# Attention and experts: a values' projection moved behind two groups of scores, and one-hots spread over more units

## The edit

In the experts' VectorE code, the one-hots of an expert are no longer built all in units 0 and 1 of the expert before it. The code and the first two pieces are built one expert earlier, in units 4 (code), 5 and 6 (one piece each); the other two pieces stay in units 0 and 1, one each. The first expert of a stage still builds all of the second's. In attention's TensorE code, the first piece of a chunk stays where it was except in a block's first chunk, where it comes behind the third group of scores and the last turned group.

```diff
@@ ffn_experts, vector @@
                     if u == UE - 1 and not final:
                         x_low(e + 1, 1 - q, i + 1 + q)
-                    if u == 0 and not final:
-                        fd.code(dve, e + 1, e)
-                    if u < 2 and not final:
-                        fd.onehot(dve, e + 1, e, 2 * u)
-                        fd.onehot(dve, e + 1, e, 2 * u + 1)
+                    if first(e):
+                        if u == 0:
+                            fd.code(dve, 1, 0)
+                        if u < 2:
+                            fd.onehot(dve, 1, 0, 2 * u)
+                            fd.onehot(dve, 1, 0, 2 * u + 1)
+                    elif u < 2 and not final:
+                        fd.onehot(dve, e + 1, e, 2 + u)
                     if u == 4 and not final:
                         index(e + 1, 1 - q)
+                    if u >= 4 and u < UE - 1 and not last:
+                        if u == 4:
+                            fd.code(dve, e + 2, e + 1)
+                        else:
+                            fd.onehot(dve, e + 2, e + 1, u - 5)
                     n = e * UE + u
                     hid.product(dve, n + N0, u)
@@ attention, tensor, chunk @@
-                piece(0)
+                if j:
+                    piece(0)
                 if far:
                     scores(n + 2, b2, j2, b2 % 2, 2)
                 scores_turned(n, j, s, 3)
+                if not j:
+                    piece(0)
                 if far:
                     scores(n + 2, b2, j2, b2 % 2, 3)
                 products(n, b, j, s, 0)
```

## What the kernel has to compute

```python
def ffn(x):                      # x = layernorm(x)
    scores = softmax(x @ gate_w.T).T
    topk_weight, topk_idx = top_k(scores, C)          # C = 512 tokens for each of 16 experts
    xg = x[topk_idx]
    h = gelu(einsum('ecd,eid->eci', xg, Wg)) * einsum('ecd,eid->eci', xg, Wu)
    eo = einsum('eci,edi->ecd', h, Wd) * topk_weight[..., None]
    out = zeros_like(x).at[topk_idx.reshape(-1)].add(eo.reshape(-1, d))
    return out + gelu(x @ Sg.T) * (x @ Su.T) @ Sd.T

def attention(x):                # x = layernorm(x); 32 chunks of 128 tokens, 16 heads of 16
    q, k, v = proj(wq, bq), proj(wk, bk), proj(wv, bv)
    intra = softmax(q @ k.T * scale) @ v               # inside a chunk
    inter = softmax(causal(q @ mean_k.T * scale)) @ mean_v   # over the chunks' means
    return (intra + inter) @ wo.T + bo

x = x + 0.5 * ffn(norm(x)); x = x + attention(norm(x)); x = x + 0.5 * ffn(norm(x))
```

## Baseline

| | before |
|---|---|
| median of 3 runs | 2024.38 us (2023.27 to 2026.79) |
| profiled execution, own time | 2019.49 us |
| its span | 2017.5 us |
| TensorE matmul busy | 1898.4 us (94%) |
| VectorE busy | 1467.2 us (73%) |
| ScalarE busy | 777.7 us (39%) |
| GpSimd busy | 456.2 us (23%) |
| granted TensorE clock, mean | 0.986 |

### Profiler output for the unedited kernel

How to read it: one execution, slowest core, us unless ns; L and a number is a source line. 1 busy time by engine, 2 the same in 40 slices (tenths; PEclk the granted TensorE clock), 3 DMA queues, 4 the chain that set the end, 5 groups by cost and what they waited for, 6 DMA issues and landing times. The chain is left out here.

```text
span 2017.5 us, 35702 instructions
## 1 busy us (share of the span) xinstructions
PE 1898.4 (94%) x12391; PEld 1659.3 (82%) x12391; DVE 1467.2 (73%) x2966; ACT 777.7 (39%) x1358; POOL 456.2 (23%) x353
## 2 busy tenths in 40 slices
PE   7999999999999996799999996999999999999996
PEld 4888888888888884699998984788888888888885
DVE  6776778777787773777877656686777877778773
ACT  7334333333333332344444335433333333333331
POOL 0001223323333233111111100001133332332322
PEclk9999999999999998899999998999999999999998
DMA  8323444434444432845444405523344444443431
GB/s 277 79 43 71 122 122 105 131 108 118 118 109 121 114 88 71 186 127 140 134 128 117 117 29 188 152 32 74 101 120 126 105 128 110 118 118 107 121 108 21
DMA packets 154381, 227.07 MB, mean 113 GB/s; under 512 B 23972, under 2 KB 102308, under 8 KB 154020
## 3 DMA queue, kind: packets, MB, share of 16 engines
q1 hardware_dynamic: 120676, 182.43, 30.2%
q0 software_dynamic: 33024, 43.01, 12.4%
q10 hardware_dynamic: 576, 0.26, 0.1%
HBM read 170.07 MB, written 63.44 MB: 116 GB/s over the span
## 5 line engine op out<-in xcount | busy, mean ns | idle before, releaser
L125 PE MATMUL f_bank<-f_xth,f_w_part 128*128 128x512 f32 x2560 | 860.6, 397 | 0.0
L125 PEld LDWEIGHTS f_bank<-f_w_part,f_h_part 128*128 128x128 f32 x3840 | 500.4, 189 | 75.8 <-DVE f_h_part L384 38.9
L125 PEld LDWEIGHTS f_bank<-f_xth,f_w_part 128*128 128x128 f32 x2560 | 481.3, 188 | 98.3
L125 PE MATMUL f_bank<-f_w_part,f_h_part 128*128 128x256 f32 x3840 | 518.8, 285 | 32.2 <-DVE f_h_part L384 28.2
L125 PE MATMUL f_bank<-f_xtl,f_w_part 128*128 128x512 f32 x1280 | 503.5, 393 | 0.0
L361 ACT ACTIVATE f_x_or_hidden<-f_bank 128x512 f32<-128x512 f32 x320 | 192.2, 600 | 664.5 <-PE f_bank L125 664.4
L368 DVE TENSOR_TENSOR f_x_or_hidden<-f_x_or_hidden,f_bank 128x512 f32<-128x512 f32 x320 | 218.9, 684 | 253.9 <-ACT f_x_or_hidden L361 152.5
L125 PEld LDWEIGHTS f_bank<-f_xtl,f_w_part 128*128 128x128 f32 x1280 | 240.7, 188 | 37.5
L949 DVE TENSOR_TENSOR f_w_part<-f_w_raw,f_w_part 128x768 fp32r<-128x768 f32 x248 | 235.8, 952 | 18.2 <-ACT f_w_part L907 18.1
L384 DVE TENSOR_TENSOR f_h_part<-f_x_or_hidden,f_h_part 128x512 fp32r<-128x512 f32 x320 | 221.4, 692 | 29.8 <-ACT f_h_part L377 12.6
L907 ACT ACTIVATE f_w_part<-f_w_raw 128x768 fp32r<-128x768 f32 x248 | 209.1, 844 | 0.0
(11 more groups left out here) (209 smaller groups left out, 1847.2 us busy)
## 6 DMA issues: line engine op xcount, KB each, us to landing
f_w_raw<-in_expert_w SPq DMA_DIRECT2D x248, 384.0 KB, 3.1
at_k_stack<-k_rows SPq DMA_DIRECT2D x189, 64.0 KB, 2.4
at_q_stack<-q_rows SPq DMA_DIRECT2D x21, 512.0 KB, 7.5
q_rows<-at_q_part SPq DMA_DIRECT2D x32, 256.0 KB, 2.6
k_rows<-at_k_part SPq DMA_DIRECT2D x32, 256.0 KB, 8.5
table<-f_xn_or_y SPq DMA_DIRECT2D x8, 512.0 KB, 5.0
table<-f_gathered SPq DMA_DIRECT2D x8, 512.0 KB, 4.4
x_after_ffn<-f_xn_or_y POOLq DMA_DIRECT2D x8, 512.0 KB, 6.1
```

What stands on the lines that cost most here:

```text
L125: ins = pe.matmul(out, lhs[a], rhs[b], start=first and n == 0, stop=last and n == 2, skip_group_check=True)
```

## A guess before measuring

The prediction took TensorE to bound both expert stages and nearly all of attention. Its sum was 2024.4 - 26 (experts) + 5 (attention) = 2003.4 us; it forecast 2003.5 us, range 1998 to 2012.

## Timing with the edit

The kernel now needs 0.7% less time.

| | before | after |
|---|---|---|
| median (runs) | 2024.1 us (4) | 2010.22 us (4; 2009.41 to 2011.75) |
| ratio after / before | | 0.993, 95% interval 0.9913 to 0.9947 |
| span of the profiled execution | 2017.5 us | 2007.4 us |
| its own time | 2019.49 us | 2009.41 us |
| granted TensorE clock, mean | 0.986 | 0.980 |

The kernel is 13.9 us faster, inside the forecast range, but 6.7 us slower than the forecast of 2003.5 us. The profiled execution of the kernel before, at 2019.49 us, was faster than the four timed runs beside it (2023.27 to 2026.79 us), so the two spans differ by only 10.1 us.

A forecast was written before the change was run, and what follows sets the result against it.

The forecast's parts named there:

- The experts: 28 times 0.93 us, 26 us saved: Experts: removing TensorE's unit 1 wait saves 0.93 us in each of 14 experts in two stages, 26 us in all.
- spare time of some 0.4 us in unit 1: Experts' unit 1: with one one-hot fewer, the low part ends near 532.2, some 0.4 us before it is wanted.
- The strongest way to the other side: Experts: one-hots in units 5 and 6 move a 1 us wait there; no gain, about 2029 us; slower 0.05.
- Attention: products about 0.8 us later in six blocks: Attention, six blocks: scores now ahead of the first values' projection await the first maximum, so products start about 0.8 us later.
- 6 times 0.8 is 5 us lost: Attention: the later start of products in six blocks costs 5 us in all, with nothing seen to give it back.
- Why the wait is there: Attention, six blocks: scores need the first maximum, which VectorE runs after the key sums, until about 888.87.

## Looking back

### Why the prediction was right, and where its sum was off

The main cause of the outcome: spreading the one-hots took 28 waits of TensorE out of the experts, worth 26.4 us in the trace (13.1 and 13.3 us in the two stages); with this half alone the kernel took 1996.42 us against 2023.54. Moving the values' projection gave about half of that back: alone it made the kernel 12.8 us slower (2036.33 us).

- **The experts: 28 times 0.93 us, 26 us saved.** Right in mechanism and size. It was read from one stall: the start against the usual pitch (0.85 us), plus a slower restart (0.08). The forecast spare time of some 0.4 us in unit 1 was 0.42 us. Units 4 to 6, which took the moved work, made TensorE wait for no hidden part in the ten experts from 255 to 625 us.
- **The strongest way to the other side**, that the wait would move to later units, did not happen: the 28 waits are gone and no new one stands in the experts.
- **Attention: products about 0.8 us later in six blocks.** Right as a wait. TensorE's gap at the head of a block grew from 0.88 to 1.74 us, and the head by 0.86 us, 5.2 us in six.
- **"6 times 0.8 is 5 us lost": the term that was mis-sized.** Attention's half costs about 13 us: 12.8 us alone, 13.8 us on top of the experts' half. The prediction took the gap for lost time alone and left out what a longer gap does to the work behind it. Behind a gap of 1.74 us the granted clock was at its lower level (1.2 GHz) for a part of three of the six heads, and twelve matmuls that take 1.63 us took 2.73 us in one and 1.95 and 1.96 us in the other two, where the clock fell later; each such head lost another 1.55 us or so, 4.7 us in the profiled execution. With six matmuls that nobody reads put in the gap, the waits for the maximum ended as late as before, the clock stayed at 2.4 GHz in all six heads and the time fell from 2010.22 to 2002.91 us. Why three heads fell and three did not, behind the same gap, is open. The filled gap shows that the gap brings the lower clock on; it was not only argued.
- **Why the wait is there** was read rightly: the third group of scores needs the first maximum, which stood behind the key sums on VectorE. With the second key sums behind that maximum the gap was 0.88 us again and the kernel took 1998.68 us.
- **The first block (block 0)** was not in the sum. In the four kernels with the later projection its first chunks took 29.5 to 30.5 us, in the two without it 27.1 and 27.6. In the kernel before its two halves of 15 us had a mean clock of 0.77 and 0.89, after the change 0.66 and 0.77. So some 2 to 3 us are lost there too, on stretches that are at the lower clock for longer. Neither the filled gap nor the earlier maximum touched block 0, and it fits that the latter stayed 2.3 us above the experts' half alone (1998.68 against 1996.42 us). That the later projection keeps the clock low there is argued from these numbers; no run tested it alone.
- **The last chunks** were not in the sum either. In the profiled execution after, another 1.6 us went to a lower clock there, where the kernel before had one such stretch as well; with the earlier maximum there were two, and with the experts' half alone none, so the 2.3 us may stem from there too. Each of these stretches began 0.9 to 2.4 us behind a wait of only 0.82 us for a maximum. Why they came in some executions and not in others is open.

The measured time fell inside the forecast range (1998 to 2012 us) although the term for attention was less than half of what it cost. The experts' gain is the larger term and came out as forecast, and the range left 8.5 us above the forecast, of which 6.7 us were needed.

By the Trainium skill, "TensorE: Matmul & The Clock Gate", section "A second HAM failure mode: psum-queue depth-cycling", a kernel whose TensorE idles briefly and often between groups of matmuls can switch between its two clock levels, and loses throughput to the fall and the return. The traces agree, with gaps that come once in a head: three heads of six fell behind a gap of 1.74 us, none behind one of 0.88 us.

### What to carry to other kernels

VectorE, with more work than time in a unit, stalled TensorE although its mean load is 73%; moving the same work to units with idle time ahead of their deadline recovered each stall in full, and one such stall, times its count, was a sound estimate. When work is moved behind a step that waits for another engine, look at what that engine does just ahead of what is wanted: putting one 0.7 us reduction behind the wanted one was worth 11.5 us. And price a longer gap in TensorE at more than its length: count the chance that the matmuls behind it run at the lower clock.

### What the runs showed of the hardware that was not expected

- A gap in TensorE of 1.74 us let the granted clock fall to 1.2 GHz behind some block heads (three of six in one profiled execution, four of six in another) and not behind others of the same form; behind gaps of 0.88 us no head fell, in 18 heads of three kernels. The clock fell after TensorE had resumed, 0.2 to 1.8 us behind the gap in the full change.
- The length of the gap is not all. In the last chunks of attention, behind waits of 0.82 us, a stretch at the lower clock began in 8 cases of 18 (three such waits in each of six traces), one of them in the kernel before. Its wait, and the two stretches behind it (the granted clock stands behind the number of instructions, 1.00 and then 0.51):

```profile
1188.79 0.50 PE L1827 MATMUL at_scores<-at_k_stack,at_q_stack 96*128 96x256 f32 x2 [0.82 <-DVE at_minus_max L1618]
```

```profile
1188.80:1191.10 2.30, 2.18 (x17) 1.00 0.00 0
1191.10:1194.50 3.40, 3.40 (x19) 0.51 0.00 0
```

- Six matmuls of 512 columns (1.45 us) with no use, put in the gap of 1.74 us, kept the clock at 2.4 GHz in all six heads and made the kernel 7.3 us faster. That is more than the 4.7 us that the three slow heads of one execution lost; the two profiled executions differ by 4.2 us. Whether the other executions of the full change lost more heads, as the one with attention's half alone did, no trace shows.
